# GpSimd instead of ScalarE rounds every second weight unit

## The chip, the cores and the metric

One core of a Trainium2 chip runs the whole program. The metric is device time in microseconds for one execution. Engines: TensorE (matmuls; PE in the rows, its weight loads PEld), VectorE (DVE), ScalarE (ACT), GpSimd (POOL) and SyncE (SP). Each engine works through its own queue of instructions in order and meets the others at semaphores. DMAs are issued from the queues of SP, GpSimd and ScalarE and run on the core's DMA engines.

## The reference

For 512 samples of 64 items with 768 features, the program pools the items, gates eight experts by the head D of each sample, and ends in a small softmax.

```python
scores = jnp.where(mask, jnp.einsum('bld,d->bl', x, aw), -jnp.inf)
p = jax.nn.softmax(scores, axis=-1)
feature = jnp.einsum('bl,bld->bd', p, x)
g_h = jax.nn.relu(jnp.einsum('bd,hdk->bhk', feature, gW1) + gb1)
g_all = jax.nn.softmax(jnp.einsum('bhk,hke->bhe', g_h, gW2) + gb2, axis=-1)
gate = g_all[jnp.arange(b), D]
h1 = jax.nn.relu((jnp.einsum('bd,edk->ebk', feature, eW1) + eb1[:, None]) * inv1[:, None] + bn1_b[:, None])
h2 = jax.nn.relu((jnp.einsum('ebk,eko->ebo', h1, eW2) + eb2[:, None]) * inv2[:, None] + bn2_b[:, None])
rep = jnp.einsum('be,ebo->bo', gate, h2)
out = (jnp.einsum('bo,hoc->bhc', rep, hW) + hb)[jnp.arange(b), D]
return jax.nn.softmax(out, axis=-1)
```

All data are float32. x is 100 MB, the weights (gW1, eW1, eW2) some 66 MB as they are loaded here.

## The kernel before

**Two halves of the batch.** The batch is cut into two chunks of 256 samples (`NCH`). For each chunk, x comes in rounds of 0.75 MB times four (`xring`, four rounds deep, issued by SP). VectorE multiplies each tile of x by aw and sums (`score_tiles`, into `prod_out`), ScalarE sums the rows for the mask (`sum_rows`, into `copy_out`), a softmax runs over the scores, and TensorE adds the weighted items to the features (`add_features`). The first 16 rounds run alone; the rounds of the second chunk are mixed, a third of a round at a time, with the weight work of the first (`x_at`, `to_score`).

**Weight units.** A panel is 384 output columns of one weight matrix over six blocks of 128 inputs; a unit is half a panel, three blocks, 128x1152 elements. There are 112 units (`UNITS`, `SLOTS`): per chunk four gate heads ("g"), and for eight experts the two halves of the first layer ("a", "b") and the second layer ("c"). TensorE takes them in that order, one per slot `s`.

**Splitting.** A matmul in fp32r is made exact by parts: a weight is rounded to fp32r (`whi`), the rest is the low part (`wlo`), and three products stand for one (hi·hi, hi·lo, lo·hi; lines 947 to 949; the second chunk's first layer joins two of them in a wider matmul, lines 954 to 957). 106 of the units are split. Only the second layer of the first chunk's first three experts runs in plain float32 (`is_native`, buffer `w2raw`).

A split unit passes four engines:

- GpSimd issues its load into one of four `wraw` buffers (line 422), once the low part four units back is done (`lo_ready`).
- ScalarE rounds it into one of three `whi` buffers (`split_hi`, line 442), once the load has landed (`wait_loaded`) and TensorE has done with the unit three back (`wait_unit_used`). It adds one to `hi_ready`.
- VectorE subtracts (`split_lo`, line 668), once `hi_ready` has come to the unit's number, and adds one to `lo_ready`.
- TensorE's `unit` waits for `lo_ready`.

`SPLITS[u]` counts the split units up to u; the buffer of a unit is that count modulo 4 (`wraw`) or 3 (`whi`, `wlo`). Rounding and low part run `AHEAD` = 2 slots ahead of TensorE: in slot s, ScalarE and VectorE prepare unit s + 2. The order on each engine is fixed by the code of its loop over the slots. On ScalarE the rounding stands in one loop with `read_panel` (the reads of finished PSUM banks, lines 494 to 501), `sum_rows`, `softmax_exp` and `place_probs`; on VectorE the low part stands with `score_tiles`, `mask_scores`, `split_h1`, `join_parts` and `add_expert`. GpSimd's queue holds, after its set-up, only the loads.

Of the kernel before, what the change touches and what calls it, by code (L numbers as in the profile page):

```python
# [22 lines left out]
RAW = 4  # L23
# [15 lines left out]
def rec_kernel(nc, x, D, aw, gW1, gb1, gW2, gb2, eW1, eb1, bn1_g, bn1_b, eW2, eb2, bn2_g, bn2_b, hW, hb, out):  # L39
# [16 lines left out]
    with ExitStack() as ctx:  # L56
# [6 lines left out]
        def sem(name):  # L63
            return ctx.enter_context(nc.semaphore(name))
# [26 lines left out]
        def is_split(u):  # L91
            c, kind, q, _ = UNITS[u]
            return kind != "c" or not is_native(c, q)
# [3 lines left out]
        for u in range(SLOTS):  # L97
            SPLITS.append((SPLITS[-1] if SPLITS else 0) + is_split(u))
        SPLIT_UNITS = [u for u in range(SLOTS) if is_split(u)]

        def raw_slot(u):
            return (SPLITS[u] - 1) % RAW
# [189 lines left out]
        feat_ready = sem("feat_ready")  # L292

        hi_ready = sem("hi_ready")
        lo_ready = sem("lo_ready")
        half_used = sem("half_used")
        z_ready = sem("z_ready")
# [37 lines left out]
        def wait_loaded(eng, u):  # L335
            _, _, q, half = UNITS[u]
            if is_split(u):
                eng.wait_ge(w_loaded[raw_slot(u)], 16 * ((SPLITS[u] - 1) // RAW + 1))
            else:
                eng.wait_ge(w2_loaded[half], 16 * (q + 1))  # L340
# [42 lines left out]
        @block.gpsimd  # L383
        def _(pool):
            nc.gpsimd.memset(ident[:, :], 0.0).then_inc(ident_zero, 1)
            pool.wait_ge(ident_zero, 1)
            nc.gpsimd.affine_select(out=ident[:, :], in_=ident[:, :], compare_op=ALU.not_equal, fill=1.0,
                                    base=0, pattern=[[-1, P]], channel_multiplier=1).then_inc(ident_ready, 1)


            pool.wait_ge(zeroed, 1)
            pool.wait_ge(scored, 2)
            for a, at, src in ((0, 0, eb1), (0, N1, bn1_g), (0, 2 * N1, eb2), (1, 0, bn1_b), (1, N1, bn2_g),
                               (1, N1 + N2, bn2_b), (1, N1 + 2 * N2, gb1)):
                src = src.rearrange("e (m p) -> (e m) p", p=P)
                pool.dma_start(prm_rows[at:at + src.shape[0], a, :], src).then_inc(prm_loaded, 16)

            pool.dma_start(D_i.bitcast(I32), D.rearrange("(b p) -> b p", p=P)).then_inc(prm_loaded, 16)
            pool.dma_start(gW2_rows, gW2.rearrange("h (m p) e -> (h m) (p e)", p=P)).then_inc(prm_loaded, 16)
            pool.dma_start(hW_rows, hW.rearrange("h (m p) c -> (h m) (p c)", p=P)).then_inc(prm_loaded, 16)  # L400
            pool.dma_start(gb2_bc[:, :, :], gb2.partition_broadcast(P)).then_inc(prm_loaded, 16)
            pool.dma_start(hb_bc[:, :, :], hb.partition_broadcast(P)).then_inc(prm_loaded, 16)

            for u in range(SLOTS):
                c, kind, q, half = UNITS[u]
                if u in (0, 2):

                    r = FIRST_ROUNDS - 1
                    pool.wait_ge(x_loaded[r % RING_ROUNDS][CG - 2 if u == 0 else CG - 1], x_count(r))
                ks = slice(KU * half, KU * half + KU)  # L410
                if kind == "g":
                    src = gW1_v[q, :, ks, :]
                elif kind == "c":
                    src = eW2_v[q, :, ks, :]
                else:
                    cols = UNIT_COLS * (kind == "b")
                    src = eW1_v[q, :, ks, cols:cols + UNIT_COLS]
                if is_split(u):
                    if SPLITS[u] > RAW:

                        pool.wait_ge(lo_ready, SPLITS[u] - RAW)
                    pool.dma_start(wraw[:, raw_slot(u), :, :], src).then_inc(w_loaded[raw_slot(u)], 16)  # L422
                else:
                    if q == 0:

                        pool.wait_ge(logits_ready, 1)
                    else:
                        wait_unit_used(pool, unit_of(c, "c", q - 1, half))
                    pool.dma_start(w2raw[:, half, :, :], src).then_inc(w2_loaded[half], 16)

        @block.scalar
        def _(act):
            act.dma_start(aw_bc[:, :], aw.partition_broadcast(P)).then_inc(aw_loaded, 16)

            def split_hi(u):
                if u >= SLOTS or not is_split(u):
                    return
                wait_loaded(act, u)
                if SPLITS[u] > SPLIT:

                    wait_unit_used(act, SPLIT_UNITS[SPLITS[u] - 1 - SPLIT])
                nc.scalar.activation(whi[:, split_slot(u), :, :], wraw[:, raw_slot(u), :, :],  # L442
                                     ACT.Copy).then_inc(hi_ready, 1)
# [201 lines left out]
        def _(dve):  # L645
# [18 lines left out]
            def split_lo(u):  # L664
                if u >= SLOTS or not is_split(u):
                    return
                dve.wait_ge(hi_ready, SPLITS[u])
                nc.vector.tensor_tensor(wlo[:, split_slot(u), :, :], wraw[:, raw_slot(u), :, :],  # L668
                                        whi[:, split_slot(u), :, :].bitcast(F32), ALU.subtract).then_inc(lo_ready, 1)

# [532 lines left out]
```

## Time and profile before

| What | Value |
|---|---|
| Median of 3 runs | 584.88 us (584.25 to 585.24) |
| Span of the profiled execution, first to last instruction | 581.4 us |
| TensorE matmul busy | 515.3 us (89%) |
| TensorE weight load busy | 407.1 us (70%) |
| VectorE busy | 479.8 us (83%) |
| ScalarE busy | 460.1 us (79%) |
| GpSimd busy | 88.6 us (15%) |
| HBM read | 167.32 MB, 288 GB/s over the span |

The profiled execution's own time is known by its span alone; the difference of its 581.4 us to the median, 3.5 us, is what lies around the span. Busy shares are averages over stages that differ: up to 132 us x streams alone, from there to about 367 us x streams beside weight work, and after that only weight work is left. So shares are to be read by stage, and a wait counts only where the engine that waits sets the end.

### The profile page before, as it was taken

The numbers are of one execution on the slowest core, as the hardware profiler recorded it, in microseconds if no ns is written. First come the engines' busy times: TensorE is split into PE (matmuls) and PEld (weight loads), VectorE is DVE, ScalarE is ACT, GpSimd is POOL, SyncE is SP. The second block draws the span as 40 slices with busy tenths as digits, with TensorE's granted clock in tenths as the row PEclk, the third lists the DMA queues.
The fourth block names the chain that finished last, engine by engine and source line by source line (L and its number), as shares of the span: only waits on it lengthen the run. The fifth ranks groups of instructions, "written<-read, shape, count | busy, mean of one in ns | idle before, by whom it ended". The sixth has DMA issues, their size and how long they took to land.

```text
span 581.4 us, 10779 instructions
## 1 busy us (share of the span) xinstructions
PE 515.3 (89%) x3974; PEld 407.1 (70%) x3974; DVE 479.8 (83%) x917; ACT 460.1 (79%) x959; POOL 88.6 (15%) x130
## 2 busy tenths in 40 slices
PE   0476556879999999999999999999999999999995
PEld 0111112335987888878888888889889998999894
DVE  6899998998998897979999999664477686768673
ACT  5899999897999788988999899655566666666662
POOL 3100000002113020211121211112212222222200
PEclk9967888589999999999999999999999999999999
DMA  8999999998999999999999974545546756575620
GB/s 313 377 400 403 402 399 402 401 394 331 407 389 398 385 391 393 390 393 391 362 340 369 377 268 123 173 144 164 166 139 187 208 167 195 166 211 165 193 82 0
DMA packets 52053, 168.02 MB, mean 289 GB/s; under 512 B 4629, under 2 KB 4757, under 8 KB 52001
## 3 DMA queue, kind: packets, MB, share of 16 engines
q1 hardware_dynamic: 35344, 100.68, 45.2%
q0 software_dynamic: 16512, 66.27, 34.7%
q8 instruction: 31, 0.51, 0.4%
q10 hardware_dynamic: 144, 0.39, 0.2%
q14 instruction: 22, 0.17, 0.1%
HBM read 167.32 MB, written 0.00 MB: 288 GB/s over the span
## 4 chain that ended last, share of the span: by engine, by line
PE 49%; DMA 30%; DVE 14%; issue 5%; ACT 2%; SPq 0%; POOL 0%; DVEq 0%; ACTq 0%
DMA xring<-in_r_x_dram 29%; PE banks L957 9%; PE banks L947 8%; PE banks L949 8%; PE banks L948 8%; DVE prod_out L680 6%; PE banks L956 5%; DVE wlo L668 4%; PE banks L1034 4%; PE banks L1003 3%; PE banks L954 2%; PE banks L955 1%; DMA wraw<-in_L_rec_gW_dram 1%; DVE h L771 1%; ACT copy_out L457 1%
## 5 line engine op out<-in xcount | busy, mean ns | idle before, releaser
L680 DVE CUSTOM_DVE_ANT_0 prod_out<-xring,aw_bc 128x768 bf16<-128x768 f32 x256 | 233.3, 948 | 8.6 <-DMA xring<-in_r_x_dram 7.0
L457 ACT ACTIVATE copy_out<-xring 128x768 bf16<-128x768 f32 x256 | 212.8, 833 | 11.4 <-DMA xring<-in_r_x_dram 10.4
L668 DVE TENSOR_TENSOR wlo<-wraw,whi 128x1152 fp32r<-128x1152 f32 x106 | 142.6, 1351 | 32.9 <-ACT whi L442 32.8
L442 ACT ACTIVATE whi<-wraw 128x1152 fp32r<-128x1152 f32 x106 | 122.8, 1159 | 49.6 <-PE banks L949 27.2
L947 PE MATMUL banks<-feat,whi 128*128 128x256 f32 x432 | 124.6, 288 | 1.9 <-ACT h L499 0.6
L949 PE MATMUL banks<-feat,wlo 128*128 128x256 f32 x432 | 122.2, 283 | 0.0
L948 PE MATMUL banks<-feat,whi 128*128 128x256 f32 x432 | 122.1, 283 | 0.0
L1034 PE MATMUL banks<-xring,pwin 128*32 128x384 f32 (+1 forms) x1024 | 112.6, 579 | 9.6 <-ACT pwin L475 9.6
L422 POOL DMA_DIRECT2D wraw<-in_L_rec_eW_dram x90 | 68.5, 761 | 246.0 <-DVE wlo L668 240.1
L957 PE MATMUL banks<-feat,whi 128*128 128x512 f32 x240 | 86.4, 396 | 0.0
L947 PEld LDWEIGHTS banks<-feat,whi 128*128 128x128 f32 x432 | 82.8, 192 | 2.9 <-ACT w2raw L501 1.0
L948 PEld LDWEIGHTS banks<-feat,whi 128*128 128x128 f32 x432 | 82.8, 192 | 0.0
L949 PEld LDWEIGHTS banks<-feat,wlo 128*128 128x128 f32 x432 | 82.7, 191 | 0.0
L1034 PEld LDWEIGHTS banks<-xring,pwin 128*32 128x32 f32 x1024 | 32.0, 124 | 60.2 <-issue 44.8
L947 PE MATMUL banks<-h_hi,whi 128*128 128x256 f32 x234 | 67.1, 287 | 2.3 <-DVE h_lo L736 1.5
L956 PE MATMUL banks<-feat,wlo 128*128 128x256 f32 x240 | 67.3, 280 | 0.0
L948 PE MATMUL banks<-h_lo,whi 128*128 128x256 f32 x234 | 66.2, 283 | 0.0
L949 PE MATMUL banks<-h_hi,wlo 128*128 128x256 f32 x234 | 66.1, 283 | 0.0
L499 ACT ACTIVATE h<-banks,bias,scale 128x256 f32<-128x256 f32 x96 | 51.6, 557 | 16.6 <-PE banks L949 15.4
L957 PEld LDWEIGHTS banks<-feat,whi 128*128 128x128 f32 x240 | 45.2, 188 | 8.5
L457 ACT ACTIVATION_READ_ACCUMULATOR copy_out<-xring 128x1 f32 x256 | 48.1, 188 | 0.0
L947 PEld LDWEIGHTS banks<-h_hi,whi 128*128 128x128 f32 x234 | 44.8, 191 | 3.5 <-issue 2.3
(118 smaller groups left out, 565.6 us busy)
## 6 DMA issues: line engine op xcount, KB each, us to landing
xring<-in_r_x_dram SPq DMA_DIRECT2D x128, 768.0 KB, 8.5
wraw<-in_L_rec_eW_dram POOLq DMA_DIRECT2D x90, 576.0 KB, 5.1
wraw<-in_L_rec_gW_dram POOLq DMA_DIRECT2D x16, 576.0 KB, 4.8
w2raw<-in_L_rec_eW_dram POOLq DMA_DIRECT2D x6, 576.0 KB, 8.4
aw_bc<-in_L_rec_aw_dram ACTq DMA_DIRECT2D x1, 384.0 KB, 5.4
w2raw<-in_L_rec_gW_dram POOLq DMA_DIRECT2D x1, 48.0 KB, 5.5
h<-in_L_rec_eb_dram POOLq DMA_DIRECT2D x1, 24.0 KB, 5.3
h<-in_L_rec_bn_g_dram POOLq DMA_DIRECT2D x1, 24.0 KB, 5.1
```

The source lines that it names most:

```text
L422: pool.dma_start(wraw[:, raw_slot(u), :, :], src).then_inc(w_loaded[raw_slot(u)], 16)
L442: nc.scalar.activation(whi[:, split_slot(u), :, :], wraw[:, raw_slot(u), :, :], ACT.Copy).then_inc(hi_ready, 1)
L457: nc.scalar.activation(copy_out[:, t % 2, :], x_in[:, r % RING_ROUNDS, j, i, :], ACT.Copy, accum_out=rowsum[:, r % 2, t:t + 1]).then_inc(s ...
L499: ins = nc.scalar.activation(dest, src, ACT.Relu, bias=bias[:, col:col + 1], scale=scale[:, col:col + 1])
L668: nc.vector.tensor_tensor(wlo[:, split_slot(u), :, :], wraw[:, raw_slot(u), :, :], whi[:, split_slot(u), :, :].bitcast(F32), ALU.subtract) ...
L680: nc.vector.tensor_tensor_reduce(out=prod_out[:, t % 2, :], in0=x_in[:, r % RING_ROUNDS, j, i, :], in1=aw_bc[:, :], scale=1.0, scalar=0.0, ...
L947: nc.tensor.matmul(psum_tile, w_hi, a_hi, start=first, stop=False)
L948: nc.tensor.matmul(psum_tile, w_hi, a_lo, start=False, stop=False)
L949: return nc.tensor.matmul(psum_tile, w_lo, a_hi, start=False, stop=last)
L956: nc.tensor.matmul(bank[:, 0:CHUNK], w_lo, a[:, 0, :], start=False, stop=False)
L957: return nc.tensor.matmul(bank, w_hi, both, start=False, stop=last)
L1034: last = nc.tensor.matmul(feat_ps[32 * j:32 * j + 32, half, 0:DM // 2 + half], pwin[:, 2 * j + i, at:at + 32], xring[:, r % RING_ROUNDS, j, i,
```

## The change

Every second split unit, from the sixth unit on, is rounded on GpSimd by a `tensor_copy` instead of on ScalarE. `is_pool` names these units, `POOL_SPLITS` counts them, and a semaphore of its own, `pool_hi_ready`, tells VectorE of them. GpSimd's `split_hi` waits for the same two events as ScalarE's. In GpSimd's loop it stands behind the issue of the load two units later. ScalarE skips these units; VectorE's `split_lo` waits for the one counter or the other. Nothing changes in what TensorE does.

```diff
+        def is_pool(u):
+            return is_split(u) and u >= RAW and SPLITS[u] % 2 == 0
+        POOL_SPLITS = []
+        for u in range(SLOTS):
+            POOL_SPLITS.append((POOL_SPLITS[-1] if POOL_SPLITS else 0) + is_pool(u))
...
         @block.gpsimd
...
+            def split_hi(u):
+                if u < 0 or not is_pool(u):
+                    return
+                wait_loaded(pool, u)
+                if SPLITS[u] > SPLIT:
+                    wait_unit_used(pool, SPLIT_UNITS[SPLITS[u] - 1 - SPLIT])
+                nc.gpsimd.tensor_copy(whi[:, split_slot(u), :, :], wraw[:, raw_slot(u), :, :]).then_inc(pool_hi_ready, 1)
...
                     pool.dma_start(w2raw[:, half, :, :], src).then_inc(w2_loaded[half], 16)
+                split_hi(u - AHEAD)
+            for u in range(SLOTS - AHEAD, SLOTS):
+                split_hi(u)
...
         @block.scalar
...
             def split_hi(u):
-                if u >= SLOTS or not is_split(u):
+                if u >= SLOTS or not is_split(u) or is_pool(u):
                     return
...
         @block.vector
...
             def split_lo(u):
                 if u >= SLOTS or not is_split(u):
                     return
-                dve.wait_ge(hi_ready, SPLITS[u])
+                if is_pool(u):
+                    dve.wait_ge(pool_hi_ready, POOL_SPLITS[u])
+                else:
+                    dve.wait_ge(hi_ready, SPLITS[u] - POOL_SPLITS[u])
```

On GpSimd, the weight loads stood in long runs. `wraw` and `w2raw` are the buffers for weights, gW and eW the matrices in HBM; these are all of its rows after the set-up, before the change:

```order
L422 DMA wraw<-in_L_rec_gW_dram 128x1152 x8
L422 DMA wraw<-in_L_rec_eW_dram 128x3x384 x4
L429 DMA w2raw<-in_L_rec_eW_dram 128x3x384 x2
L422 DMA wraw<-in_L_rec_eW_dram 128x3x384 x4
L429 DMA w2raw<-in_L_rec_eW_dram 128x3x384 x2
L422 DMA wraw<-in_L_rec_eW_dram 128x3x384 x4
L429 DMA w2raw<-in_L_rec_eW_dram 128x3x384 x2
L422 DMA wraw<-in_L_rec_eW_dram 128x3x384 x30
L422 DMA wraw<-in_L_rec_gW_dram 128x1152 x8
L422 DMA wraw<-in_L_rec_eW_dram 128x3x384 x48
```

After the change the same queue begins so, behind the same set-up, and goes on with two loads and a cast in turn to its end:

```order
L440 DMA wraw<-in_L_rec_gW_dram 128x1152 x8
L420 CAST whi<-wraw 128x1152
L440 DMA wraw<-in_L_rec_eW_dram 128x3x384 x2
L420 CAST whi<-wraw 128x1152
L440 DMA wraw<-in_L_rec_eW_dram 128x3x384 x2
L420 CAST whi<-wraw 128x1152
L447 DMA w2raw<-in_L_rec_eW_dram 128x3x384 x2
L420 CAST whi<-wraw 128x1152
L440 DMA wraw<-in_L_rec_eW_dram 128x3x384 x4
```

Each cast (51 in all) came in between loads that had stood next to each other; the loads keep their order.

On ScalarE, this is a piece of its queue while x of the second chunk is still scored, around 330 us in the trace (h are the results of the experts' layers, `copy_out` the row sums, `prob` and `pwin` the softmax), before the change:

```order
L442 ACTIVATE whi<-wraw 128x1152
L499 ACTIVATE h<-banks,bias,scale 128x256
L457 ACTIVATE copy_out,rowsum<-xring 128x768 x2
L464 ACTIVATE prob<-banks,neg_max 8x64 x2
L457 ACTIVATE copy_out,rowsum<-xring 128x768
L442 ACTIVATE whi<-wraw 128x1152
L457 ACTIVATE copy_out,rowsum<-xring 128x768 x2
L499 ACTIVATE h<-banks,bias,scale 128x256 x2
L442 ACTIVATE whi<-wraw 128x1152
L499 ACTIVATE h<-banks,bias,scale 128x256
```

And after it:

```order
L463 ACTIVATE whi<-wraw 128x1152
L520 ACTIVATE h<-banks,bias,scale 128x256
L478 ACTIVATE copy_out,rowsum<-xring 128x768 x2
L485 ACTIVATE prob<-banks,neg_max 8x64 x2
L478 ACTIVATE copy_out,rowsum<-xring 128x768 x3
L520 ACTIVATE h<-banks,bias,scale 128x256 x2
L463 ACTIVATE whi<-wraw 128x1152
L520 ACTIVATE h<-banks,bias,scale 128x256
```

One rounding of two is gone and the row sums on both sides of it have closed up; the rest stands as it stood. VectorE and TensorE have the same instructions in the same order as before.

## Rows read from the trace of the kernel before

**Rows 1.** The page: span and busy time of each engine.
```profile
span 581.4 us, 10779 instructions
PE 515.3 (89%) x3974; PEld 407.1 (70%) x3974; DVE 479.8 (83%) x917; ACT 460.1 (79%) x959; POOL 88.6 (15%) x130
```

**Rows 2.** Busy time by stage; columns in the first line.
```profile
core 0: us, PE busy (x) PEld busy (x) DVE busy (x) ACT busy (x) POOL busy (x), PEclk, DMA share, GB/s
0.00:132.00 132.00, 76.86 (x516) 24.73 (x520) 120.06 (x300) 117.94 (x305) 7.04 (x18) 0.81 1.01 386
...
165.00:265.00 100.00, 99.11 (x808) 80.57 (x808) 85.20 (x178) 88.26 (x199) 16.71 (x22) 1.00 1.03 392
265.00:363.00 98.00, 97.28 (x870) 83.39 (x868) 97.06 (x174) 92.24 (x198) 16.74 (x22) 1.00 0.88 317
363.00:437.00 74.00, 73.35 (x592) 65.76 (x591) 46.67 (x70) 42.91 (x73) 13.45 (x20) 1.00 0.52 160
437.00:556.00 119.00, 119.00 (x794) 109.18 (x793) 87.11 (x104) 78.73 (x105) 28.16 (x37) 1.00 0.62 185
```

**Rows 3.** Waits, 165 to 575 us: who for whom, us, times, longest.
```profile
PE banks L947 <- DVE h_lo L736: 1.5, 1, 1.5
PE banks L947 <- ACT h L499: 1.2, 2, 0.7
...
ACT whi L442 <- DMA wraw<-in_L_rec_eW_dram: 1.0, 1, 1.0
```

**Rows 4.** Timeline: one low part on DVE, its unit's first matmul; start, us.
```profile
359.24 1.34 DVE L668 TENSOR_TENSOR wlo<-wraw,whi 128x1152 fp32r<-128x1152 f32 x1
...
361.92 0.36 PE L947 MATMUL banks<-h_hi,whi 128*128 128x256 f32 x1
```

**Rows 5.** The page's group of the rounding: busy us, mean ns, idle before.
```profile
L442 ACT ACTIVATE whi<-wraw 128x1152 fp32r<-128x1152 f32 x106 | 122.8, 1159 | 49.6 <-PE banks L949 27.2
```

**Rows 6.** DVE's longest wait, 165 to 265 us: us, times, longest.
```profile
DVE wlo L668 <- ACT whi L442: 7.1, 6, 1.7
```

**Rows 7.** POOL's own small instructions by line and form.
```profile
L387 POOL TENSOR_SCALAR_AFFINE_SELECT ident<-ident 128x128 f32<-128x128 f32 x1 | 0.3, 284 | 0.2 <-POOL ident L385 0.2
L385 POOL MEMSET ident<- 128x128 f32 x1 | 0.2, 205 | 0.3 <-POOLq L1191 0.3
...
L1191 POOL MEMSET const-float32-0.0<- 128x1 f32 x1 | 0.1, 93 | 0.2 <-issue 0.2
```

**Rows 8.** Timeline of POOL from 313 us: one load, idle before it in brackets.
```profile
313.49 0.76 POOL L422 DMA_DIRECT2D wraw<-in_L_rec_eW_dram  x1 [4.01 <-DVE wlo L668]
```

**Rows 9.** Timeline of ACT and DVE: one unit's rounding and low part.
```profile
307.37 1.15 ACT L442 ACTIVATE whi<-wraw 128x1152 fp32r<-128x1152 f32 x1
...
311.83 1.35 DVE L668 TENSOR_TENSOR wlo<-wraw,whi 128x1152 fp32r<-128x1152 f32 x1
```

**Rows 10.** DVE by line and form, 265 to 363 us.
```profile
L680 DVE CUSTOM_DVE_ANT_0 prod_out<-xring,aw_bc 128x768 bf16<-128x768 f32 x54 | 49.3, 948 | 0.0
L668 DVE TENSOR_TENSOR wlo<-wraw,whi 128x1152 fp32r<-128x1152 f32 x22 | 29.7, 1348 | 0.9 <-ACT whi L442 0.9
L760 DVE TENSOR_TENSOR h_lo<-h,h_hi 128x768 fp32r<-128x768 f32 x7 | 6.7, 958 | 0.2
...
L758 DVE CAST h_hi<-h 128x768 fp32r<-128x768 f32 x7 | 3.8, 549 | 0.0
L775 DVE TENSOR_TENSOR rep<-rep,h 128x768 f32<-128x768 f32 x4 | 3.8, 958 | 0.1
```

**Rows 11.** Timeline of ACT, DVE and PE around 448 us.
```profile
447.58 1.17 ACT L442 ACTIVATE whi<-wraw 128x1152 fp32r<-128x1152 f32 x1 [0.98 <-PE banks L957]
...
447.62 2.62 DVE L668 TENSOR_TENSOR wlo<-wraw,whi 128x1152 fp32r<-128x1152 f32 x2
...
450.44 0.39 PE L954 MATMUL banks<-feat,whi 128*128 128x512 f32 x1
```

**Rows 12.** All instructions of DVE on wlo: ns least, median, most; first and last start.
```profile
L668 DVE TENSOR_TENSOR wlo<-wraw,whi x106: 1334/1351/1360, 140.6 to 564.1; 128x1152 fp32r<-128x1152 f32 x106
```

More of the change, by code:

```diff
@@ L294, in rec_kernel @@
         hi_ready = sem("hi_ready")
+        pool_hi_ready = sem("pool_hi_ready")
         lo_ready = sem("lo_ready")
```

## The prediction

> **What bounds the kernel now.** I read the page's busy line first, then a table by stage, then the waits, then single rows. The busy line alone says little: TensorE 89%, VectorE 83%, ScalarE 79%, GpSimd 15% [rows 1]. By stage [rows 2] there are three kernels in one. Up to 132 us only x streams in and the DMA engines are at 1.01 of their time; no weight is rounded there, so the change doesn't touch it. From 165 us to the end TensorE is busy 99.11 of 100, 97.28 of 98, 73.35 of 74 and 119.00 of 119 us: it sets the end. Its waits say the same from the other side: between 165 and 575 us the longest of the matmul rows' waits are 1.5 us for h_lo and 1.2 us for ScalarE's reads of the banks, and none is for a weight unit [rows 3]. So ScalarE, which is to be relieved, isn't what TensorE waits for.
>
> The reader should look at VectorE in the same table. From 165 to 265 us it has 100 − 85.20 = 14.8 us of idle, from 363 us on about a quarter to a third, but from 265 to 363 us it is busy 97.06 of 98 us. That stretch has two bounds at once: TensorE, and VectorE close behind it. How close is in two single rows at its end: the low part of a unit starts at 359.24 us, takes 1.34 us, so ends at 360.58, and its first matmul runs at 361.92 [rows 4]. The lead is 1.34 us. Whatever is added to VectorE in this stretch beyond its idle and this lead, TensorE waits for.
>
> **What the change removes.** 106 units are rounded, 1159 ns each on ScalarE [rows 5]; the 51 with an even number in the order of split units, from the sixth unit on, leave it. 51 × 1.16 = 59 us off ScalarE. Of the units whose low parts lie between 265 and 363 us, 22 [rows 10], that is 12. I price this at nothing: TensorE waits for ScalarE's reads 1.2 us [rows 3], and VectorE waits for ScalarE's rounding 7.1 us between 165 and 265 us [rows 6] but 0.9 us between 265 and 363 us [rows 10], just where it is short of time.
>
> **What it adds.** 51 casts of 128x1152 on GpSimd. No row of before shows one. The nearest are GpSimd's own small instructions [rows 7]: a memset takes 93 ns for one element a partition and 205 for 128, so 112/127 = 0.88 ns an element; an affine select, which also reads, takes 284 ns for 128, so 191/127 = 1.50 ns. At 1152 elements that is 0.09 + 1.01 = 1.10 us and 0.09 + 1.73 = 1.82 us. A copy reads, which the memset does not, and tests nothing, which the select does; I take the middle, T = 1.46 us, and keep both ends.
>
> The Trainium skill (GPSIMD Engine Reference, section 4.1 Engine selection) calls one-input work on GpSimd roughly line-rate; at the 1.2 GHz of its section 1 that would be an estimated 0.96 us for 1152 elements, a little under my lower end. With it the sum below would come to 8.4 us. No run here shows a cast on that engine yet.
>
> **Where the cast stands.** GpSimd issues the loads, and each cast goes in behind the load of the unit two further on. It waits for its own load and for the whi buffer's last reader, as ScalarE did. Behind it on GpSimd's queue stand the next two loads. Before, those start when a low part is done, after idle times such as 4.01 us [rows 8]; a cast of 1.5 us in that idle moves a load by little, and a load that comes a microsecond later is hidden too: of all the waits for whi between 165 and 575 us only 1.0 us is for a weight DMA [rows 3]. VectorE's low part of the same unit waits for the cast instead of for ScalarE; since the cast can start when the buffer comes free, without other work ahead of it, it is ready no later than before if T stays under the gap. In the stretch at 307 us, for instance, ScalarE rounded from 307.37 to 308.52 and VectorE took the result at 311.83 [rows 9]: 3.3 us of cover for a longer cast.
>
> **What it costs VectorE.** The cost is not the wait but sharing. Most of VectorE's work in the tight stretch has two inputs in SBUF: 49.3 (scores) + 29.7 (low parts) + 6.7 (h_lo) + 3.8 (rep) = 89.5 of 97.06 us, 92% [rows 10]. The rows there hint at how SBUF is read: the one-input CAST of 128x768 takes 549 ns, the two-input subtract of the same size 958 ns, so a lone input seems to come in over more than one path and a second input to use that up. Whether GpSimd reads over one of those paths no row of before shows. The bounds are: nothing, if the cast runs beside VectorE; and T for each cast, if VectorE's next two-input instruction stands still until the cast is done. I take the second. VectorE has no gaps there to let a cast through for free, and it makes no odds who goes first: if VectorE's queue holds the cast up, VectorE later waits for the cast's result by the same T.
>
> The Trainium skill (SBUF — State Buffer, section Who interferes with whom) says that a VectorE instruction with two SBUF inputs and a GpSimd instruction that reads SBUF exclude each other for a whole instruction. By this rule the sum is the one that follows, without it that of the first rival. No row of the kernel before can confirm it, as GpSimd computes there only at the start.
>
> **The sum.** From 265 to 363 us: 12 casts × 1.46 × 0.92 = 16.1 us onto VectorE, less its idle of 98 − 97.06 = 0.9 us, less the lead of 1.3 us: 13.9 us that TensorE waits. From 165 to 265 us: 8 casts × 1.46 = 11.7 us against 14.8 us of idle: nothing. After 437 us VectorE has idle time, but one place is tight. At 447.58 us ScalarE rounds a unit that GpSimd will round, and at 447.62 us VectorE starts the low part of the unit before it, which ends at 448.97 (two of them in one row, 1.35 us each) and is wanted at 450.44 [rows 11]. If the cast gets in first, that low part is T + 0.08 late against 1.47 us of cover: 0.07 us, and the place comes back once per expert, eight times: 0.5 us. Before 165 us and in the tail I see nothing. Sum: +14.4 us. With T = 1.10: 12.1 − 2.2 = +9.9. With T = 1.82: 20.1 − 2.2 = 17.9, and 0.43 × 8 = 3.4, so +21.3.
>
> The span of the profiled execution is 581.4 us [rows 1]; 584.88 is the median of the runs, so 3.5 us lie around the span, and I take them as unchanged. 581.4 + 14.4 + 3.5 = 599.3, said as 599 us; the same sum with both ends of T gives 594.8 and 606.2 us.
>
> **Rivals.**
> No exclusion: the casts run beside VectorE. Then nothing on TensorE's path moves: 584.9 us. For it: GpSimd's load issues of about 0.76 us run beside VectorE now, and the low parts stay between 1334 and 1360 ns [rows 8, 12]. Against it: those issues need not read tensors as a cast does.
>
> Faster: the relief is worth something. VectorE's 7.1 us of waits for ScalarE's rounding [rows 6] go by half, ScalarE answers TensorE's banks sooner, and TensorE gets back the 1.2 us that it waits for ScalarE [rows 3]: 584.9 − 1.2 = 583.7 us. It needs casts that don't disturb VectorE, and decides only when T × 12 × 0.92 stays under the 2.2 us of idle and lead, that is with a disturbance below 0.2 us a cast.
>
> A dear cast: rounding in software, 2.3 us, twice what ScalarE takes. Then 12 × 2.3 × 0.92 − 2.2 = 23.2 us; the first stretch overflows, 8 × 2.3 − 14.8 = 3.6; the later place costs (2.3 + 0.08 − 1.47) × 8 = 7.3. Together +34: 619 us. For it: no GpSimd row shows a cast, and the select is already dearer than ScalarE's. Against it: a copy has less to do an element than the select.
>
> **Chances.** Forecast (casts of about 1.0 to 2.0 us that hold VectorE up) 0.69; no exclusion 0.14; faster 0.04; dear cast 0.13. The forecast's own range is 593 to 608 us. To leave out no more than two in ten, the range reaches down over the case without exclusion, to 584, and up to 609; outside are the faster case and nearly all of the dear one. 0.2% of this time is 1.2 us, about what a measurement of this kernel can tell from no change. Faster by more: 0.05; within: 0.13; slower: 0.82.
>
> **What would show it.** The cast's own row gives T, though spans on GpSimd are rough. If I am right, in the stretch that held 265 to 363 us some scores and low parts on VectorE last longer by up to T or stand apart, TensorE's waits for wlo or for what VectorE hands on go from nothing to about 14 us, x's last load comes that much later, and ScalarE's busy share drops by a tenth without use. The step "before 265 us for nothing" is wrong if TensorE waits for VectorE there; the step on loads is wrong if GpSimd's casts or ScalarE's rounding wait for weight DMAs. The whole is wrong if VectorE's durations stay as they are, or if TensorE's waits sit after 437 us instead.

## The result and the profile after

The changed kernel takes 596.89 us (median of 4 runs, 596.83 to 597.99), the kernel before, beside it, 584.81 us (4 runs, 584.25 to 585.24). The ratio is 1.0206, with a 95% interval of 1.0189 to 1.0223: 12.1 us slower.

The page of the changed kernel, span and busy time of each engine, answers to [rows 1]:

```profile
span 595.0 us, 10779 instructions
PE 521.8 (88%) x3974; PEld 410.0 (69%) x3974; DVE 502.3 (84%) x917; ACT 407.5 (68%) x908; POOL 166.9 (28%) x181
```

ScalarE gave up 460.1 − 407.5 = 52.6 us, and the same number of instructions on VectorE took 502.3 − 479.8 = 22.5 us longer. Where that hurts is seen in the table by stage of the changed kernel, which answers to [rows 2] and has its columns (window and its length in us, then busy us of PE, PEld, DVE, ACT, POOL with instructions, granted clock of TensorE, DMA share, GB/s):

```profile
165.00:265.00 100.00, 99.07 (x810) 80.79 (x809) 91.67 (x178) 80.53 (x195) 30.19 (x30) 1.00 1.03 392
265.00:363.00 98.00, 90.97 (x797) 77.18 (x800) 97.39 (x159) 74.12 (x172) 32.31 (x32) 1.00 0.85 308
363.00:376.00 13.00, 11.62 (x101) 9.77 (x94) 12.90 (x23) 8.93 (x20) 3.27 (x4) 1.00 0.45 129
376.00:437.00 61.00, 60.50 (x514) 54.60 (x513) 38.55 (x51) 23.71 (x47) 20.42 (x25) 1.00 0.52 158
...
450.00:570.00 120.00, 120.00 (x804) 110.27 (x804) 89.30 (x101) 59.86 (x87) 57.90 (x55) 1.00 0.64 186
570.00:595.00 25.00, 17.15 (x115) 16.09 (x113) 11.29 (x22) 7.51 (x15) 2.36 (x1) 0.86 0.01 2
```

From 165 to 265 us VectorE is busy 6.5 us more than before and TensorE as busy as before, 99.07 against 99.11. From 265 to 363 us VectorE is full, 97.39 of 98 us, but does fewer instructions (159 instead of 174), and TensorE stands still for 7.0 us; before it was 0.7. The crowded stretch now goes on to 376 us, with another 1.4 us of TensorE's idle time. (Together 8.4 us; the 9.8 us below are taken from ends of matmuls and hold what the busy column doesn't show as idle.) From 376 to 437 us another 0.5 us is lost, and then nothing until the tail, where the granted clock is 0.86.

To compare stages whose times shift, I also read from each trace when TensorE's last matmul of a weight unit ends, and took differences. "Tail" is from the end of unit 109 to the end of the span. The numbers are us:

```
kernel                                       units 0-29  29-53   53-107  107-109  tail
before                                          127.76   101.58  180.30    6.39   15.53
after                                           127.52   111.41  180.29    6.39   17.90
E1 unused casts in 29-53                        130.06   113.57  180.29    6.39   15.58
E2 unused memsets in 29-53                      130.94   102.19  180.30    6.39   15.55
E3 only the casts of 29-53                      127.66   111.40  180.30    6.39   15.55
E4 relief of ScalarE alone                      130.93   100.47  180.30    6.39   15.46
E5 only the casts before 29                     128.96   101.57  180.30    6.39   15.48
E6 only the casts of 55-107                     128.16   101.57  180.30    6.39   15.73
E7 only the casts of 109, 111                   127.78   101.59  180.30    6.39   18.18
E8 all 25 units of 29-53 cast on GpSimd         129.37   124.00  180.29    6.39   15.77
E9 casts everywhere but in 29-53 and tail       128.35   101.59  180.30    6.39   15.56
E10 as E1, casts of half the size               129.12   108.39  180.29    6.39   15.73
```

The loss has two places: units 29 to 53, 111.41 − 101.58 = 9.8 us, and the tail, 17.90 − 15.53 = 2.4 us. Together 12.2 us, against 12.1 us between the medians. (The first column differs by up to 3.4 us between profiled executions, also between kernels that do the same there, so no loss under that size is read from it. Also, the profiled execution of before reached the end of unit 0 at 149.83 us, that of after at 151.53: the spans differ by those 1.7 us more than the stages explain.)

What happens in units 29 to 53 stands in single rows. Ahead, the timeline of the changed kernel around 311 us, DVE's rows and then POOL's (start, us, engine, line, operation, out<-in, idle before in brackets):

```profile
310.05 0.96 DVE L799 TENSOR_TENSOR rep<-rep,h 128x768 f32<-128x768 f32 x1
310.93 1.90 DVE L704 CUSTOM_DVE_ANT_0 prod_out<-xring,aw_bc 128x768 bf16<-128x768 f32 x1
...
312.76 1.35 DVE L692 TENSOR_TENSOR wlo<-wraw,whi 128x1152 fp32r<-128x1152 f32 x1
310.56 1.46 POOL L420 CAST whi<-wraw 128x1152 fp32r<-128x1152 f32 x1 [2.10 <-PE banks L973]
```

A score row takes 1.90 us here, where the mean of its kind before was 948 ns [rows 10]. The cast ends at 312.02, and 0.8 us later the score ends: nearly all of its 0.95 us of work came after the cast. And the cast, which takes 1.14 us when nothing is in its way, took 1.46: as I read it, it had itself waited for the row before, which ends at 311.01. VectorE's rows have no idle time in brackets. Neither engine shows a wait; each counts it as its own work.

By line and form, 265 to 376 us of the changed kernel (busy us, mean ns, idle before), which answers to [rows 10]:

```profile
L704 DVE CUSTOM_DVE_ANT_0 prod_out<-xring,aw_bc 128x768 bf16<-128x768 f32 x55 | 57.7, 1085 | 0.0
L692 DVE TENSOR_TENSOR wlo<-wraw,whi 128x1152 fp32r<-128x1152 f32 x22 | 30.6, 1390 | 0.0
L784 DVE TENSOR_TENSOR h_lo<-h,h_hi 128x768 fp32r<-128x768 f32 x8 | 8.5, 1062 | 0.3
...
L710 DVE TENSOR_SCALAR penalty<-rowsum 128x8 f32<-128x8 f32 x7 | 2.1, 294 | 0.0
```

The means rise only by 14% (948 to 1085), since the 12 casts of this window each lengthen one instruction. Compared one by one with the usual duration of their kind, 12 instructions are longer by 0.57 to 1.31 us, 11.18 us in all: 0.93 us a cast. I call this the charge below. One of the 12 is a row of `penalty` with 128x8 elements, which has one input. The thirteenth cast of the stretch falls behind this window and holds such a row too, while VectorE is still without a gap:

```profile
378.48 1.46 DVE L710 TENSOR_SCALAR penalty<-rowsum 128x8 f32<-128x8 f32 x1
```

With its 1.46 − 0.16 = 1.30 us the 13 casts charge 12.5 us.

### The profile page after: what moved, and what is told of

Read it like the earlier page. It is cut to its first block, busy times and chain, and to the rows that moved or that the text cites. A ratio compares the mean times of both kernels' runs of the same rounds, so it can differ in the third digit from the quotient of the medians.

```text
span 595.0 us, 10779 instructions
## 1 busy us (share of the span) xinstructions
PE 521.8 (88%) x3974; PEld 410.0 (69%) x3974; DVE 502.3 (84%) x917; ACT 407.5 (68%) x908; POOL 166.9 (28%) x181
## 4 chain that ended last, share of the span: by engine, by line
PE 44%; DMA 25%; DVE 19%; issue 8%; ACT 2%; POOL 1%; POOLq 0%; SPq 0%; DVEq 0%; ACTq 0%
DMA xring<-in_r_x_dram 24%; DVE prod_out L704 10%; PE banks L981 9%; PE banks L971 7%; PE banks L973 7%; PE banks L972 7%; DVE wlo L692 5%; PE banks L980 5%; PE banks L1027 2%; PE banks L1058 2%; PE banks L978 2%; PE banks L979 1%; DMA wraw<-in_L_rec_gW_dram 1%; DVE h L795 1%; ACT copy_out L478 1%
## 5 line engine op out<-in xcount | busy, mean ns | idle before, releaser
L704 DVE CUSTOM_DVE_ANT_0 prod_out<-xring,aw_bc 128x768 bf16<-128x768 f32 x256 | 243.3, 987 | 8.1 <-DMA xring<-in_r_x_dram 6.5
L692 DVE TENSOR_TENSOR wlo<-wraw,whi 128x1152 fp32r<-128x1152 f32 x106 | 148.0, 1397 | 37.4 <-POOL whi L420 26.2
L1058 PE MATMUL banks<-xring,pwin 128*32 128x384 f32 (+1 forms) x1024 | 115.1, 589 | 9.6 <-ACT pwin L496 8.8
L420 POOL CAST whi<-wraw 128x1152 fp32r<-128x1152 f32 x51 | 80.2, 1572 | 119.9 <-PE banks L973 58.5
L463 ACT ACTIVATE whi<-wraw 128x1152 fp32r<-128x1152 f32 x55 | 63.6, 1157 | 2.4 <-PE banks L973 2.4
```

Of the source, the lines that this page charges most:

```text
L420: nc.gpsimd.tensor_copy(whi[:, split_slot(u), :, :], wraw[:, raw_slot(u), :, :]).then_inc(pool_hi_ready, 1)
L704: nc.vector.tensor_tensor_reduce(out=prod_out[:, t % 2, :], in0=x_in[:, r % RING_ROUNDS, j, i, :], in1=aw_bc[:, :], scale=1.0, scalar=0.0, ...
L1058: last = nc.tensor.matmul(feat_ps[32 * j:32 * j + 32, half, 0:DM // 2 + half], pwin[:, 2 * j + i, at:at + 32], xring[:, r % RING_ROUNDS, j, i,
```

## The experiments

E1 and E2 ask whether the loss is sharing or waiting. E1 is the kernel before, ScalarE rounding everything, with 13 casts added on GpSimd in the places of units 29 to 53; nobody uses what they give. (ScalarE waits once for the last of them, before it writes to that memory; the trace shows no idle time of ScalarE for it.)

```diff
+        spare = feat[:, NCH - 1, :, :, :].rearrange("p k a n -> p (k a) n")[:, 0:9, P:2 * P]
...
+            def extra(u):
+                if u < 0 or not is_extra(u):
+                    return
+                wait_loaded(pool, u)
+                if SPLITS[u] > SPLIT:
+                    wait_unit_used(pool, SPLIT_UNITS[SPLITS[u] - 1 - SPLIT])
+                pool.wait_ge(spare_ready, spares[0])
+                spares[0] += 1
+                nc.gpsimd.tensor_copy(spare, spare.bitcast(F32)).then_inc(spare_ready, 1)
...
+                extra(u - AHEAD)
```

> The kernel before, in which ScalarE still rounds every unit, and beside it GpSimd runs 13 casts of 128x1152 in place on memory that nobody uses yet, at the places where the changed kernel casts units 29 to 53. No engine waits for their results (ScalarE waits once, for the last of them, before a read near 385 us). Theory, exclusion: VectorE's instruction beside each cast lasts about 0.93 us longer, as in the changed kernel, so 13 x 0.93 less the idle and lead of 2.2 us: +9 to +11 us, 594 to 596 us. Rival, the wait for the cast's result makes the loss and the sharing nothing: 584.8 us. Rival, the loads that stand behind a cast make it: the same +9 to +11 us, but with VectorE's durations unchanged.

Measured: 597.98 us (596.65 to 598.67) against 584.39; ratio 1.0228, interval 1.0203 to 1.0253. Casts that nobody waits for cost no less than the change, so the loss is sharing, not the wait for their result. VectorE's charge is 11.4 us over 12 instructions, about as expected. The loss is larger than the 9 to 11 us expected: 13.6 us between the medians, and 12.0 us in the stretch, more than the charge. The comparison with E3, behind E4, comes back to that.

E2 is the same with a memset, which writes the same 128x1152 elements and reads nothing.

```diff
-                nc.gpsimd.tensor_copy(spare, spare.bitcast(F32)).then_inc(spare_ready, 1)
+                nc.gpsimd.memset(spare.bitcast(F32), 0.0).then_inc(spare_ready, 1)
```

> The same as the run with spare casts, but each cast is a memset of the same 128x1152 region: GpSimd writes as much and reads nothing. Theory, it is VectorE's second read that the cast holds up: VectorE's two-input instructions keep 0.95 and 1.35 us and the time stays at 584.8 us, within 1.2. Rival, any GpSimd access of that length holds VectorE up: +8 to +11 us like the casts. Rival, the loads behind them are late: as with the casts, since a memset takes about as long.

Measured: 584.97 us against 584.39; ratio 1.0007, interval 0.9989 to 1.0026. The rows of POOL and DVE by line and form from 265 to 385 us show why. First E1 (its POOL row, then DVE's), then E2:

```profile
L423 POOL CAST feat<-feat 128x1152 fp32r<-128x1152 f32 x13 | 23.2, 1783 | 25.5 <-issue 25.4
...
L706 DVE CUSTOM_DVE_ANT_0 prod_out<-xring,aw_bc 128x768 bf16<-128x768 f32 x57 | 58.0, 1053 | 0.0
L694 DVE TENSOR_TENSOR wlo<-wraw,whi 128x1152 fp32r<-128x1152 f32 x26 | 36.9, 1421 | 0.1
```

```profile
L423 POOL MEMSET feat<- 128x1152 f32 x13 | 13.9, 1066 | 33.3 <-issue 30.2 <-DMA wraw<-in_L_rec_eW_dram 3.1
...
L706 DVE CUSTOM_DVE_ANT_0 prod_out<-xring,aw_bc 128x768 bf16<-128x768 f32 x57 | 52.1, 949 | 0.0
L694 DVE TENSOR_TENSOR wlo<-wraw,whi 128x1152 fp32r<-128x1152 f32 x28 | 37.8, 1349 | 3.3 <-ACT whi L466 3.2
...
L712 DVE TENSOR_SCALAR penalty<-rowsum 128x8 f32<-128x8 f32 x8 | 4.1, 510 | 0.0
```

Beside memsets of 1066 ns the scores take 949 ns and the low parts 1349, as before: what shuts out VectorE's two-input work is GpSimd's reading, which the memset lacks. The `penalty` rows with one input are the exception: three of eight were held, up to 1.38 us instead of 0.16, by memsets (2.8 us in all, without effect on the time).

The Trainium skill (SBUF — State Buffer, section Who interferes with whom) states this pair of rules: VectorE with two SBUF inputs excludes a GpSimd instruction that reads, not one that only writes, while VectorE's copy, cast and tensor_scalar in their modes that use both ports exclude GpSimd altogether. The traces agree with the first (0.95 us a cast on scores, nothing under the memset) and are in line with the second on `penalty` (1.13 us instead of 0.16). No run here tells which mode the row was in.

E10 asks what the charge is made of: E1 with casts of half the size.

```diff
-        spare = feat[:, NCH - 1, :, :, :].rearrange("p k a n -> p (k a) n")[:, 0:9, P:2 * P]
+        spare = feat[:, NCH - 1, :, :, :].rearrange("p k a n -> p (k a) n")[:, 0:9, P:P + P // 2]
```

> The kernel before with the same 13 added casts as in the full-size case (units 29 to 53, on memory nobody reads yet), but each of 128x576 instead of 128x1152; ScalarE still rounds every unit. The full-size case lengthened 12 VectorE instructions by 11.4 us in all, 0.95 us each, though one cast by itself takes 1.14 us. Theory: VectorE is held while the cast streams its elements, and some 0.19 us at the cast's start hold nobody. Then a cast of half the size takes about 1.14 - 0.475 = 0.67 us by itself, the lengthened VectorE instructions take about 0.475 us more each, 12 x 0.475 = 5.7 us in all, and the run is 4 to 6 us longer than before: 588.5 to 590.5 us. Rival: the price is one per instruction, whatever its size (a hand-over of the port): 0.95 us stay, 11.4 us in all, about 598 us. Second rival: the charge is a fixed part of the cast's duration, 0.83 of 0.67 us, 0.56 each: 6.7 us in all.

Measured: 589.94 us (588.33 to 591.6) against 583.76; ratio 1.0091, interval 1.0064 to 1.0119. The rows of the cast, all its instructions (least, median, most ns; first and last start), of E1 and then of E10:

```profile
L423 POOL CAST feat<-feat x13: 1139/1598/4181, 267.1 to 381.1; 128x1152 fp32r<-128x1152 f32 x13
```

```profile
L423 POOL CAST feat<-feat x13: 659/1082/4617, 265.6 to 374.6; 128x576 fp32r<-128x576 f32 x13
```

The least durations are casts with nothing in their way: (1139 − 659) / 576 = 0.83 ns an element, and 0.18 us that doesn't depend on the size. The charge is 5.75 us over 12 instructions; a typical held score takes 1.42 us, 0.475 more than alone. So VectorE pays for the elements (0.48 and 0.95 us) and the 0.18 us are nobody's; the price by instruction would have left 11.4 us, the fixed share 6.7. The medians and greatest durations, 1.6 and 4.2 us, are not the cast's cost; they hold, as I read it, the wait for VectorE: in E2, where nothing had to be shared with the two-input work, no memset took over 1.16 us.

TensorE loses 6.8 us in E10's stretch, 1.1 us more than the charge. Its granted clock there was 0.98, where the kernel before and E3 have 1.00; how much of the 1.1 us that is stays open. The size of the price is read from VectorE's rows, which don't hang on it.

The Trainium skill (GPSIMD Engine Reference, section 4.1 Engine selection) calls one-input work there roughly line-rate, from which the prediction estimated 0.96 us for 1152 elements. The two rows agree: 1152 × 0.83 = 0.96 us, beside the 0.18 us.

E3, E5, E6 and E7 do one part of the change each, E8 twice the middle part. They differ from the changed kernel in one line, given here for E3; the others have the conditions in the table.

```diff
         def is_pool(u):
-            return is_split(u) and u >= RAW and SPLITS[u] % 2 == 0
+            return is_split(u) and 29 <= u <= 53 and SPLITS[u] % 2 == 0
```

| | condition on u beside is_split | casts | us | before | ratio, interval |
|---|---|---|---|---|---|
| E3 | 29 to 53, every second | 13 | 594.20 | 584.39 | 1.0164, 1.0143 to 1.0186 |
| E5 | RAW to 27, every second | 9 | 584.19 | 584.43 | 0.9996, 0.9983 to 1.0009 |
| E6 | 55 to 107, every second | 27 | 585.07 | 584.43 | 1.0007, 0.9993 to 1.0022 |
| E7 | 109 on, every second | 2 | 586.48 | 584.43 | 1.0028, 1.0007 to 1.0048 |
| E8 | 29 to 53, all | 25 | 607.83 | 584.43 | 1.0396, 1.0376 to 1.0417 |
| E9 | RAW to 107 but not 29 to 53, every second | 36 | 583.94 | 583.76 | 0.9995, 0.9981 to 1.0008 |

E3, the middle alone:

> The changed kernel with only the 13 casts of units 29 to 53 on GpSimd, those for VectorE's tight stretch; ScalarE rounds all others. Theory: the stretch alone gives the time from unit 29 to unit 53 that the trace of the changed kernel lost against the one before, 111.4 - 101.6 = 9.8 us: 594.6 us, 1 us either way. Rival, the loss is spread over the whole run and each of 51 casts costs the same 0.24 us: 13 x 0.24 = +3 us, 588 us.

Its stretch takes 111.40 us, like the changed kernel's 111.41; four fifths of the loss are here. The 13 casts charge 12.5 us, as in the changed kernel, and TensorE loses 9.8: 2.7 us go into idle time and lead.

E8, twice as many there:

> All 25 units from 29 to 53 are rounded on GpSimd, not every second one; ScalarE rounds the others. Theory: the cost goes with the number of casts in the tight stretch, 25 x 0.93 = 23 us less 2.2 us of idle and lead: +19 to +23 us, 603 to 607 us. Rival, it is the alternation between the two engines that costs, and one engine for all units of the stretch brings it back: at most the +9.8 us of every second unit, 594 us. Rival, GpSimd's queue becomes the bound as its casts wait behind loads and loads behind casts: over +25 us, with waits of casts or of TensorE on weight DMAs.

The time is a little above the 603 to 607 us expected. The stretch takes 22.4 us longer, 2.3 times the loss of E3. The charge is 25.1 us for 25 casts, 1.0 each, and again 2.7 us of it don't reach TensorE: that fits idle time that is used up once. It is not a clean comparison, as the granted clock in this stretch was 0.97 and in E3's 1.00.

E5, the early part:

> The changed kernel with only the nine casts of units 5 to 27 on GpSimd, ahead of VectorE's tight stretch. Theory: each holds one instruction of VectorE up by about 0.9 us, 8 us in all, but VectorE has 14.8 us of idle from 165 to 265 us and TensorE waits for none of it: 584.4 us, within 1.5. Rival, what VectorE loses there stays with it as a late start of the tight stretch: +2 to +7 us, 586 to 591 us, with unit 29 done later after unit 0 than the 127.6 to 130.9 us of the runs so far.

Nothing in the time, though VectorE is charged: 5.8 us over the 8 casts from 165 to 265 us and 1.0 for the one before. VectorE's idle time there swallows it: busy 91.70 us in E5, 85.20 before [rows 2], and TensorE 98.95. So the same charge costs nothing one stage earlier.

E6, the late part:

> The changed kernel with only the 27 casts of units 55 to 107 on GpSimd, behind the tight stretch and ahead of the last panels. Theory: VectorE has idle time, the low part that the cast could hold goes first, TensorE's time from unit 53 to unit 107 stays 180.3 us: 584.4 us, within 1.5. Rival, my forecast's 0.07 us a place and a part of the later casts: +0.5 to +2 us.

Units 53 to 107 take 180.30 us, as before. The tight place at 447 us costs nothing.

E7, the last two units of GpSimd:

> The changed kernel with only the last two casts on GpSimd, units 109 and 111. Theory: the cast of unit 111 waits for VectorE's low part of unit 110 and takes its own 1.14 us, VectorE's last h_lo comes 1.1 us later, and TensorE at its last unit waits longer and then runs on at a lower granted clock, as in the trace of the changed kernel: +2.4 us over the last stretch (17.9 instead of 15.5 us behind unit 109), 586.8 us. Rival, the lower clock there was chance of the one profiled run: +1.1 us, 585.5 us.

Its tail takes 18.18 us instead of 15.53; the time is 2.0 us longer, and its interval lies above 1. One cast, on unit 111, makes the tail's loss. The timelines show how; first the changed kernel (POOL, then DVE), then the kernel before (DVE):

```profile
574.14 2.36 POOL L420 CAST whi<-wraw 128x1152 fp32r<-128x1152 f32 x1 [4.97 <-PE banks L981]
...
574.14 1.35 DVE L692 TENSOR_TENSOR wlo<-wraw,whi 128x1152 fp32r<-128x1152 f32 x1
576.54 1.36 DVE L692 TENSOR_TENSOR wlo<-wraw,whi 128x1152 fp32r<-128x1152 f32 x1 [1.04 <-POOL whi L420]
577.81 0.95 DVE L795 TENSOR_TENSOR h<-h,turn_ps 128x768 f32<-128x768 f32 x1
...
582.00 0.96 DVE L760 SCALAR_TENSOR_TENSOR h_lo<-h,h_hi 128x768 fp32r<-128x768 f32 x1 [1.07 <-ACT h_hi L553]
```

```profile
562.86 2.62 DVE L668 TENSOR_TENSOR wlo<-wraw,whi 128x1152 fp32r<-128x1152 f32 x2
565.39 0.95 DVE L771 TENSOR_TENSOR h<-h,turn_ps 128x768 f32<-128x768 f32 x1
...
569.59 0.96 DVE L736 SCALAR_TENSOR_TENSOR h_lo<-h,h_hi 128x768 fp32r<-128x768 f32 x1 [1.08 <-ACT h_hi L532]
```

The buffer of the last unit comes free as VectorE starts the low part of the unit before it. VectorE gets in first; the cast stands still for most of it and ends at 576.50, 2.36 us after its start. VectorE needs that cast for its next low part and waits 1.04 us. Before, ScalarE rounded beside the first low part and both low parts ran in one piece. From the first low part to the start of h_lo it is now 582.00 − 574.14 = 7.86 us, before 569.59 − 562.86 = 6.73: 1.1 us later. TensorE's waits from 570 us on in the changed kernel, and from 557 us on before (us, times, longest):

```profile
PE banks L971 <- DVE h_lo L760: 2.6, 1, 2.6
```

```profile
PE banks L947 <- DVE h_lo L736: 1.5, 1, 1.5
```

The same 1.1 us. The remaining 1.2 us lie behind that wait, in TensorE's clock. First the first matmul behind the wait and the first one behind the last unit, in the changed kernel and then before:

```profile
583.11 0.36 PE L971 MATMUL banks<-h_hi,whi 128*128 128x256 f32 x1 [2.64 <-DVE h_lo L760]
...
587.90 1.41 PE L1117 MATMUL banks<-hW_sb,rep 128*128 128x8 f32 x12
```

```profile
570.70 0.36 PE L947 MATMUL banks<-h_hi,whi 128*128 128x256 f32 x1 [1.51 <-DVE h_lo L736]
...
574.01 1.40 PE L1093 MATMUL banks<-hW_sb,rep 128*128 128x8 f32 x12
```

The 27 matmuls of the last unit take 587.90 − 583.11 = 4.79 us, before 574.01 − 570.70 = 3.31: 1.5 us more. Behind them the changed kernel is 0.2 us shorter, which is within what kernels with the same tail differ by there. Windows of the changed kernel, then of before (columns as above), show the clock:

```profile
583.00:586.00 3.00, 2.89 (x19) 2.92 (x20) 0.79 (x2) 0.56 (x1) 0.00 (x0) 0.74 0.00 0
586.00:590.00 4.00, 3.79 (x26) 3.70 (x25) 1.50 (x6) 1.13 (x2) 0.00 (x0) 0.76 0.00 0
```

```profile
571.00:574.00 3.00, 3.00 (x27) 3.00 (x26) 1.12 (x3) 1.13 (x2) 0.00 (x0) 1.00 0.00 0
574.00:578.00 4.00, 1.89 (x18) 1.80 (x16) 2.06 (x10) 1.23 (x5) 0.00 (x0) 1.00 0.00 0
```

The granted clock is 0.74 and 0.76, a mix of the two levels (1.2 and 2.4 GHz); before it is 1.00, the upper level throughout. In E7 it was the same as in the changed kernel: 2.6 us of wait, and then 0.51 from 573 to 576 us. In the other ten profiles that wait is 1.5 us, and the last unit runs at 1.00. A fall to the lower level behind a long wait of TensorE is also seen in the stretch of units 29 to 53: in E1 twice, in E8 twice and in E10 once, each soon after a wait of 1.9 us or more. But in E8 a wait of 2.4 us, which ends at 338.8 us, has no fall behind it. So the wait goes with the lower clock in these traces; that it brings it is not shown by a run that changes the wait alone.

E4 asks what the relief of ScalarE is worth by itself.

```diff
-                nc.gpsimd.tensor_copy(whi[:, split_slot(u), :, :], wraw[:, raw_slot(u), :, :]).then_inc(pool_hi_ready, 1)
...
                 if is_pool(u):
-                    dve.wait_ge(pool_hi_ready, POOL_SPLITS[u])
+                    wait_loaded(dve, u)
+                    if SPLITS[u] > SPLIT:
+                        wait_unit_used(dve, SPLIT_UNITS[SPLITS[u] - 1 - SPLIT])
```

> The changed kernel without its casts: ScalarE skips the 51 units, and nobody rounds them (VectorE subtracts what stands in the buffer, waiting for the load and the buffer itself). This leaves the rounding of every second unit out. It shows what the relief of ScalarE is worth by itself. Theory: TensorE sets the end and never waited for that rounding, 584.8 us within 1.2. Rival, the relief is worth something that the casts hide: 1 to 5 us faster, 580 to 583.6 us.

Measured: 583.67 us against 584.39; ratio 0.9991, interval 0.9975 to 1.0007. The stretch of units 29 to 53 takes 1.1 us less, the rest nothing. So the most that the change could have brought, had its casts been free, is about 1 us, and the time can't tell that from none.

E1 and E3 differ in that relief too. E1 keeps ScalarE's rounding and loses 12.0 us in the stretch with a charge of 11.4; E3 gives it up for the 13 units and loses 9.8 with 12.5. TensorE's waits there; E1 from 265 to 380 us, then E3 from 265 to 390 us:

```profile
PE banks L973 <- ACT h L525: 7.1, 6, 1.9
```

```profile
PE banks L971 <- ACT h L520: 4.9, 6, 1.1
PE banks L1036 <- DVE masked L714: 1.9, 2, 1.4
PE banks L971 <- DVE wlo L692: 1.2, 3, 0.4
```

TensorE waits longer for ScalarE in E1, 7.1 against 4.9 us, but in E3 it waits for VectorE instead, and in all it stands no longer in E1. The windows from the end of unit 29 to the end of unit 53, with two pieces of E1's, then E3's, say where the difference is:

```profile
280.51:394.09 113.58, 105.37 (x896) 88.63 (x898) 107.19 (x170) 90.83 (x192) 38.27 (x36) 0.97 0.73 252
331.00:333.00 2.00, 2.00 (x15) 1.33 (x17) 1.93 (x6) 1.96 (x7) 0.58 (x1) 0.50 1.00 310
379.00:381.00 2.00, 2.00 (x14) 1.78 (x16) 1.97 (x6) 0.49 (x3) 0.76 (x1) 0.50 0.00 0
```

```profile
278.69:390.09 111.40, 102.53 (x896) 86.68 (x898) 108.05 (x170) 78.31 (x179) 34.60 (x36) 1.00 0.74 259
```

TensorE's idle time is 113.58 − 105.37 = 8.2 us in E1 and 111.40 − 102.53 = 8.9 us in E3. The same matmuls are busy 2.8 us longer in E1, where the granted clock was twice at the lower level, both times behind a wait of 1.9 us for ScalarE's reads. So what E1 loses more stands in TensorE's busy time and not in its waits; that it is the clock's share fits, and whether ScalarE's rounding, by longer single waits, is behind it is not shown. The rows also show how TensorE's loss is labelled: what it starves for is seldom the held instruction, mostly what stands behind it.

E9 leaves out both places that cost, and keeps 36 of 51 casts.

> The changed kernel with GpSimd's casts everywhere but in units 29 to 53 and in the last two: 36 casts, 9 before unit 29 and 27 from unit 55 to 107. Theory: the whole loss sits in the two places left out, and the early and late parts are hidden together as they were one by one (0.9996 and 1.0007): same as before, 584 to 585.5 us. Rival: the two parts cost something together that neither shows alone, as the relief of ScalarE and the wait of loads behind casts add up: 587 us or more.

Measured: 583.94 us against 583.76, interval of the ratio 0.9981 to 1.0008. The early and late casts are hidden together too. It doesn't beat the kernel before by anything that can be measured, as E4 had led one to expect.

## Why the prediction was right, and where not

**The place and the mechanism held.** The stretch where VectorE had 0.9 us of idle time and 1.34 us of lead [rows 2, 4] lost 9.8 us, while the stage before it, with 14.8 us of idle time, took its 5.8 us without loss (E5). It is sharing, not waiting (E1), and what is shared is the reading (E2). The loss goes with the number of casts (E3, E8) and with their size (E10). The step on the loads held in its effect: TensorE shows no wait for a weight DMA, and E5, E6 and E9 move loads behind casts without a loss. Yet the sign that the prediction named against it is there. Casts of the changed kernel waited for weight DMAs three times between 165 and 265 us (us, times, longest):

```profile
POOL whi L420 <- DMA wraw<-in_L_rec_eW_dram: 25.6, 3, 10.2
```

These waits cost nothing, as TensorE is busy there as before (99.07 against 99.11 us); so the sign was badly chosen. The relief "priced at nothing" was worth 1.1 us in the stretch at most (E4).

**The term T was too large.** The sum took 1.46 us a cast, the middle between a memset's and an affine select's rate [rows 7], times 0.92: 16.1 us for 12 casts. Measured: 1.14 us for a cast alone, near the lower end of 1.10, and 11.18 us charged to VectorE, 0.93 a cast. Two things lie in the difference. The rate is nearly the memset's (0.83 ns an element; the memset's 0.88), so the select was the wrong neighbour. And 0.18 us of the cast hold nobody, which the step "the next instruction stands still until the cast is done" had not parted from it.

**The factor 0.92 stood for a wrong idea.** It let the casts pass for free beside VectorE's one-input work. All 12 casts of the window charge somebody, and one of the 12 is the `penalty` row with one input; in E5 three of seven are. That the two mistakes of the term, T and 0.92, go in opposite ways is luck.

**The cover was about right, the count was not.** The sum set 12 casts against 2.2 us of idle time and lead. The stretch went on behind 363 us and took in a thirteenth cast: 12.5 us charged, 9.8 lost, 2.7 covered.

**The place at 447 us was priced at 0.5 us and cost nothing:** there VectorE's low part gets in first, the cast waits, and one low part per expert is longer by 0.59 us in a stage that has the room (units 53 to 107: 180.30 and 180.29).

**"In the tail I see nothing" failed.** The tail cost 2.4 us, a fifth of the loss. It was in reach: the step that saw the race at 447 us between the cast and the low part ahead of it holds for unit 111 as well, and behind that unit there is no more work to hide it. The sentence that VectorE, where it goes first, "later waits for the cast's result by the same T" describes what happened there (1.04 us); the prediction put it to use only for the tight stretch. The clock's part, 1.2 us in all, was in no row that the prediction read.

**Time around the span.** The prediction put 3.5 us there. The timed executions lie 1.8 us above their span (596.83 and 595.0 of after); the rest is that the profiled execution of before was 1.7 us early at the end of unit 0. With the measured terms the same sum gives 581.4 + 9.8 + 2.4 + 3.5 = 597.1 us.

Of the rivals, the one without exclusion falls with E1, the faster one with E4 and the dear cast with its rows (1.14 us, not 2.3). The forecast of 599 us lies 2.1 us above the result: a middle term 4.1 us too large and 0.5 us at 447 us that didn't come, against 2.4 us of the tail that were missing. That these errors go against each other is luck.

## What to carry to other kernels

Before you give work to GpSimd, look not at how idle it is, nor at how busy the relieved engine is, but at how full VectorE is in each stage: in these runs every element that a GpSimd cast read was taken from VectorE, mostly from its two-input work, at the cast's full streaming time (0.83 ns), and cost nothing only where VectorE had the idle time. Look in the trace for lengthened rows, not for waits, as such sharing leaves no idle time behind; an unused copy of the suspected instruction, once reading and once only writing, tells it from a wait in two runs. And look at the last units apart: what is hidden fifty times can stand uncovered at the end.

## What the runs showed that I had not expected

A VectorE instruction of 128x8 elements with one input (`penalty`, 0.16 us) was held for up to 1.2 us by a GpSimd memset, which the large two-input instructions beside it passed unharmed. A late `h_lo` at the end cost its 1.1 us about twice: TensorE's clock was granted at 0.74 to 0.76 for the matmuls behind the wait. And two kernels with the same 13 casts in the same places, E1 and E3, lost 12.0 and 9.8 us in the stretch with less idle time of TensorE in the slower one: its granted clock was 0.97 instead of 1.00.
